# A dense mixture-of-experts stage: weights of the first two experts split during the attention before it, and four smaller reorderings

### Which function is being tuned?

```python
def _L1_ffn_ref(x, Wr, Wi, bi, Wo, bo):      # B*S tokens, H=192, F=768, E=8, TOP_K=2
    xf = x.reshape(-1, x.shape[-1])
    router_logits = jnp.einsum('th,eh->te', xf, Wr)
    topk_vals, topk_idx = jax.lax.top_k(router_logits, TOP_K)
    routing_weights = jax.nn.softmax(topk_vals, axis=-1)
    h = jnp.einsum('th,efh->etf', xf, Wi) + bi[:, None, :]
    h = jax.nn.gelu(h, approximate=False)
    expert_out = jnp.einsum('etf,ehf->eth', h, Wo) + bo[:, None, :]
    ...
    out = jnp.einsum('tk,tkh->th', routing_weights, gathered)
...
h = h + _L1_attn_ref(_layernorm(h, axis=-1), ...)
h = h + _L1_ffn_ref(_layernorm(h, axis=-1), ...)
...
h = h + _L3_ffn_ref(h + _L3_attn_ref(...), ...)   # layer norm, 12-head attention, layer norm, the same 8 experts
```

### What does the change do?

ScalarE and VectorE split w1 and w2 of expert 0 and w1 of expert 1 inside the attention's part of the program: ScalarE right after it has copied the tokens there (`copy(0)`), VectorE after its last instruction of the attention and before the layer norm. The carving of the memory is turned round, so that these buffers lie at its end. The token halves are signalled by four increments in place of one, and the first four hidden tiles are opened with the two products that need only the high token half; the logits are turned after the second tile's. Four bf16 matmuls of `warm` behind the logits go. The first expert's tiles are interleaved otherwise, w1 of expert 2 is split after two gated pairs, w2 of the last expert one pair earlier, and the output biases (`b2`) are multiplied ahead of the last expert's second product instead of after it.

```diff
             rounded = attention_memory.enter_context(nc.sbuf_tensor("rounded", [P, ROUNDED], F32))
         with nc.sbuf_tensor("sparse_mem", [P, SPARSE_COLS], F32) as sparse_mem, nc.sbuf_tensor("sparse_rounded", [P, SPARSE_ROUNDED], F32) as sparse_rounded:
             pass
+        moe_mem = sb("moe_mem", [P, ARENA + ROUNDED - SPLIT_COLS])
         split_mem = sb("split_mem", [P, SPLIT_COLS])
-        moe_mem = sb("moe_mem", [P, ARENA + ROUNDED - SPLIT_COLS])
         staged = sb("staged", [P, TILES * DIM])
...
 
                 group(0)
 
-            def act(self, act):
+            def act(self, act, following):
                 copies, v_sum, v_in = cnt("tokens_copied", self.g0), cnt("v_sum", self.u0[1]), cnt("v_in", self.u0[1])
                 shifted, exped = cnt("shifted", self.u0[0]), cnt("exped", self.u0[0])
...
 
                 copy(0)
+                following.ahead_act(act)
                 value(0, 0)
                 exp(0, 0)
                 value(1, 1)
...
                 nc.tensor.matmul(bank[0:EXPERTS, 6, 0:TOKENS], self.router[:, 0, :], x_split[:, 0, :], start=True, stop=False)
                 nc.tensor.matmul(bank[0:EXPERTS, 6, 0:TOKENS], self.router[:, 1, :], x_split[:, 1, :],
                                  start=False, stop=True).then_inc(cnt("logit_sum").sem, 1)
-                warm(4, 1)
 
             def turn_logits(self, pe):
...
                 s = Carve(split_mem)
-                self.w1_high, self.w1_low = ([s(P, 2, HIDDEN) for _ in range(2)] for _ in range(2))
-
-                self.w2 = [s(P, FT, 2 * DIM) for _ in range(2)]
                 self.hid_high, self.hid_low = ([s(P, FT, TOKENS) for _ in range(2)] for _ in range(2))
                 self.xa_high, self.xa_low, self.xb = (s(P, TOKENS) for _ in range(3))
-
                 self.select, self.gates_T, self.gates_high = s(P, EXPERTS), s(P, TOKENS), s(P, TILES, EXPERTS)
+                self.w2 = [s(P, FT, 2 * DIM) for _ in range(2)][::-1]
+                self.w1_high, self.w1_low = ([s(P, 2, HIDDEN) for _ in range(2)] for _ in range(2))
                 self.gate_parts, self.fold = c(P, TILES, 3 * EXPERTS), c(P, KB)
                 self.y_T = [wide4[:, k * TOKENS:(k + 1) * TOKENS] for k in range(2)]
...
@@ -1571,6 +1570,13 @@
 
             def ahead_act(self, act):
                 self.w1_act(act, 0)
+                self.w2_act(act, 0)
+                self.w1_act(act, 1)
+
+            def ahead_dve(self, dve):
+                self.w1_dve(dve, 0)
+                self.w2_dve(dve, 0)
+                self.w1_dve(dve, 1)
 
             def meanwhile_act(self, act):
                 preload(ACT.Gelu)
...
+                def part(e, f, products):
+                    n, own = FT * e + f, slice(f * P, (f + 1) * P)
+                    high, low = self.w1_high[e % 2], self.w1_low[e % 2]
+                    pairs = [(high[:, 0, own], self.xa_high), (low[:, 0, own], self.xa_high), (high[:, 0, own], self.xa_low),
+                             (high[:, 1, own], self.xb), (low[:, 1, own], self.xb)]
+                    for i in products:
+                        w, x = pairs[i]
+                        last = nc.tensor.matmul(bank[:, n % 4, 0:TOKENS], r32(w), r32(x), start=(i == 0), stop=(i == len(pairs) - 1))
+                    return last
+
+                def opening():
+                    halves = cnt("x_halves", 4 * q)
+                    pe.wait_ge(w1_low.sem, w1_low.done(0))
+                    pe.wait_ge(halves.sem, halves.done(0))
+                    for f in range(OPENED):
+                        pe.wait_ge(h_ready.sem, h_ready.done(f - 4))
+                        part(0, f, (0, 1))
+                        if f == 1:
+                            self.turn_logits(pe)
+                    pe.wait_ge(halves.sem, halves.done(3))
+                    for f in range(OPENED):
+                        part(0, f, (2, 3, 4)).then_inc(h_sum.sem, 1)
+
                 def first(e, tiles=range(FT)):
                     if e >= EXPERTS:
                         return
-                    high, low = self.w1_high[e % 2], self.w1_low[e % 2]
                     pe.wait_ge(w1_low.sem, w1_low.done(e))
                     for f in tiles:
-                        n, own = FT * e + f, slice(f * P, (f + 1) * P)
...
                         pe.wait_ge(h_ready.sem, h_ready.done(n - 4))
-                        for i, (w, x) in enumerate(pairs):
-                            last = nc.tensor.matmul(bank[:, n % 4, 0:TOKENS], r32(w), r32(x), start=(i == 0), stop=(i == len(pairs) - 1))
-                        last.then_inc(h_sum.sem, 1)
-                        if n == 1:
-                            self.turn_logits(pe)
+                        part(e, f, range(5)).then_inc(h_sum.sem, 1)
                         if n == TURN_GATES_AT:
                             turn_gates()
                         if n == SPREAD_GATES_AT:
...
 
+                def turn_biases():
+                    pe.wait_ge(h_ready.sem, h_ready.done(FT * EXPERTS - 1))
+                    for t in range(TILES):
+                        nc.tensor.matmul(bank[0:ROWS[t], t, 0:DIM], logits_T[:, t * P:t * P + ROWS[t]], self.b2, start=True, stop=False)
+
                 def turn_back():
                     parts = [(t, slice(t * P, t * P + ROWS[t]), own, y, turned) for t in range(TILES)
                              for own, y, turned in ((slice(0, KA), self.y_T[0], ident), (slice(KA, DIM), self.y_T[1], self.fold))]
-                    for t in range(TILES):
-                        nc.tensor.matmul(bank[0:ROWS[t], t, 0:DIM], logits_T[:, t * P:t * P + ROWS[t]], self.b2, start=True, stop=False)
                     pe.wait_ge(cnt("acc_in").sem, cnt("acc_in", 2 * q).done(1))
                     for t, tokens, own, y, turned in parts:
                         last = nc.tensor.matmul(bank[0:ROWS[t], t, own], y[:, tokens], turned, start=False, stop=(own.stop == DIM))
@@ -1647,13 +1672,18 @@
                             last.then_inc(cnt("back_sum").sem, 1)
 
                 self.logits_pe(pe)
-                pe.wait_ge(cnt("x_halves").sem, cnt("x_halves", q).done(0))
-                first(0)
+                opening()
+                first(0, range(OPENED, FT))
                 first(1)
                 for e in range(EXPERTS):
+                    if e == EXPERTS - 1:
+                        turn_biases()
                     for j in range(FT // 2):
                         second(e, j)
-                        first(e + 2, (2 * j, 2 * j + 1))
+                        if e == 0:
+                            first(2, ((), range(4), (4, 5))[j])
+                        else:
+                            first(e + 2, (2 * j, 2 * j + 1))
                     if e + 2 < EXPERTS:
                         spread_gates(e + 2)
                 turn_back()
...
 
             def act(self, act):
-                self.w1_act(act, 1)
                 self.logits_act(act, self.router_bias)
                 for e in range(EXPERTS):
                     for f in range(FT):
@@ -1676,17 +1705,13 @@
                                              bias=self.b1[:, n:n + 1]).then_inc(self.h_ready.sem, 1)
                         if e and f % 2 and f // 2 < ROUNDED_BY_ACT:
                             self.round_act(act, e - 1, f // 2)
-                        if f == 1 and e >= 3:
+                        if f == 1 and e >= 2:
                             self.w2_act(act, e - 1)
                     if e == 0:
 
                         act.wait_ge(cnt("exp_in").sem, cnt("exp_in", self.r).done(0))
                         nc.scalar.activation(self.ex, self.ex, ACT.Tanh, scale=0.5).then_inc(cnt("exp_out").sem, 1)
-                    if e == 0:
-                        self.w2_act(act, 0)
                     self.w1_act(act, e + 2)
-                    if e == 0:
-                        self.w2_act(act, 1)
                 self.w2_act(act, EXPERTS - 1)
                 for j in range(ROUNDED_BY_ACT):
                     self.round_act(act, EXPERTS - 1, j)
...
                     xa, xb = x_split[:, 0, :], x_split[0:KB, 1, :]
-                    ch.step(V.tensor_copy(self.xa_high.bitcast(F32R), xa))
-                    ch.step(V.tensor_copy(self.xb[0:KB].bitcast(F32R), xb))
-                    ch.settle()
-                    ch.step(V.tensor_tensor(self.xa_low.bitcast(F32R), xa, self.xa_high, ALU.subtract))
-                    ch.step(V.tensor_tensor(self.xb[KB:].bitcast(F32R), xb, self.xb[0:KB], ALU.subtract))
-                    ch.settle()
-                    dve.sem_inc(cnt("x_halves").sem, 1)
+                    halved = cnt("x_halves", 4 * self.q)
+                    V.tensor_copy(self.xa_high.bitcast(F32R), xa).then_inc(halved.sem, 1)
+                    V.tensor_copy(self.xb[0:KB].bitcast(F32R), xb).then_inc(halved.sem, 1)
+                    dve.wait_ge(halved.sem, halved.done(1))
```

(66 more changed lines are left out.)

### What did one profiled run look like?

One profiled execution on the slowest core, in us unless ns is written; L12 is line 12 of the kernel. 1 busy time (PEld: TensorE's weight loads), 2 busy tenths in 40 slices (PEclk: granted clock), 3 DMA queues, 4 the chain that ended last, 5 costly groups with the idle time before them and its releaser, 6 DMA issues.

```text
span 629.5 us, 9138 instructions; the slowest of 8 cores (626.6 to 629.5 us)
## 1 busy us (share of the span) xinstructions
PE 522.1 (83%) x3319; PEld 401.6 (64%) x3319; DVE 441.2 (70%) x811; ACT 334.2 (53%) x697; POOL 123.2 (20%) x151
## 2 busy tenths in 40 slices
PE   2736589179998999898676698997999999989996
PEld 2413277135657999856464544995577857679995
DVE  1377976575747998756699966676576355689985
ACT  0566664522466787357556421654255344677771
POOL 0000000031600000037277722001173225000000
PEclk9955699688999999997678699998999999999999
DMA  8999999999300554400000000695000000005100
GB/s 250 338 344 341 344 343 343 343 334 341 108 2 2 176 176 176 175 2 1 1 0 1 1 1 0 187 327 189 0 3 2 3 0 1 1 11 182 73 1 16
DMA packets 9422, 80.82 MB, mean 128 GB/s; under 512 B 1281, under 2 KB 1826, under 8 KB 2466
## 3 DMA queue, kind: packets, MB, share of 16 engines
q1 hardware_dynamic: 9378, 80.23, 37.5%
HBM read 80.00 MB, written 0.23 MB: 127 GB/s over the span
## 4 chain that ended last, share of the span: by engine, by line
PE 56%; DVE 25%; ACT 6%; DMA 5%; issue 4%; DVEq 1%; POOL 1%; ACTq 0%; SPq 0%; PEldq 0%; POOLq 0%; PEld 0%
PE bank L1632 8%; PE bank L1598 8%; PE bank L309 7%; DMA slot<-in_wte 3%; DVE arena L2551 3%; PE bank L1278 3%; DVE wte_parts L489 3%; PE bank L720 2%; PE bank L709 2%; DVE wide L1742 2%; PE bank L1875 2%; PE bank L686 1%; PE bank L1871 1%; PE bank L1886 1%; PE bank L417 1%
## 5 line engine op out<-in xcount | busy, mean ns | idle before, releaser
L309 PE MATMUL bank<-resident 128*128 128x512 bf16 (+1 forms) x358 | 95.1, 400 | 28.6 <-POOL rounded L2178 10.8
L309 PEld LDWEIGHTS bank<-resident 128*128 128x128 bf16 x358 | 34.2, 104 | 71.9 <-issue 24.1
L1632 PE MATMUL bank<-split_mem 128*128 128x304 f32 x480 | 73.6, 302 | 7.7 <-DVE split_mem L1563 3.9
L1598 PE MATMUL bank<-split_mem 128*128 128x304 f32 x480 | 74.9, 304 | 1.0 <-ACT wide L1675 1.0
L1632 PEld LDWEIGHTS bank<-split_mem 128*128 128x128 f32 x480 | 68.4, 188 | 9.1 <-DVE split_mem L1563 4.8
L1598 PEld LDWEIGHTS bank<-split_mem 128*128 128x128 f32 x480 | 69.0, 188 | 1.8 <-ACT wide L1675 1.5
L461 ACT ACTIVATE slot<-slot 128x896 f32<-128x896 f32 x45 | 42.1, 938 | 7.9 <-DMA slot<-in_wte 7.9
L489 DVE TENSOR_REDUCE wte_parts<-slot 128x3 f32<-128x2688 f32 x12 | 35.3, 2950 | 13.2 <-DMA slot<-in_wte 13.2
L1753 DVE TENSOR_TENSOR split_mem<-wide,split_mem 128x608 fp32r<-128x608 f32 x48 | 37.9, 790 | 9.5 <-ACT split_mem L1664 8.9
L2192 POOL TENSOR_TENSOR arena<-arena 128x608 f32<-128x608 f32 x24 | 35.8, 1491 | 24.8 <-DVE arena L2539 15.5
L2551 DVE TENSOR_TENSOR_SCAN arena<-arena,bank 128x304 f32<-128x304 f32 x48 | 35.0, 770 | 4.3 <-ACT arena L2429 2.3
(11 more groups left out here) (385 smaller groups left out, 1150.7 us busy)
## 6 DMA issues: line engine op xcount, KB each, us to landing
slot<-in_wte SPq DMA_DIRECT2D x27, 1344.0 KB, 14.4
slot<-in_experts SPq DMA_DIRECT2D x24, 1344.0 KB, 7.9
late<-in_late SPq DMA_DIRECT2D x1, 3360.0 KB, 27.7
late<-in_wo SPq DMA_DIRECT2D x1, 1728.0 KB, 14.8
slot<-in_wte SPq DMA_DIRECT2D x3, 448.0 KB, 9.5
rest<-in_rest SPq DMA_DIRECT2D x1, 1281.0 KB, 12.6
arena<-in_patches SPq DMA_DIRECT2D x1, 912.0 KB
arena<-in_w_emb SPq DMA_DIRECT2D x1, 576.0 KB
```

The lines of the kernel that those rows point to most:

```text
L309: nc.tensor.matmul(bank[:, b, first:], constants[:, 0:P], constants[:, first:], start=True, stop=True)
L1598: last = nc.tensor.matmul(bank[:, n % 4, 0:TOKENS], r32(w), r32(x), start=(i == 0), stop=(i == len(pairs) - 1))
L1632: last = nc.tensor.matmul(bank[:, y, 0:TOKENS], r32(w2[:, f, own:own + P]), r32(x), start=(e == 0 and f == 0 and i in (0, 3)), stop=(e == ...
```

### What were the times without the change?

| what | before |
|---|---|
| time, median of 3 runs | 635.62 us (634.26 to 636.0) |
| the profiled execution | 631.23 us, its span 629.5 us on the slowest core (626.6 to 629.5) |
| mean granted TensorE clock, cores | 0.904 to 0.912 |
| busy: TensorE, VectorE, ScalarE, GpSimd | 83%, 70%, 53%, 20% of the span |

### What was predicted before the run?

TensorE, busy 42.00 of 42.00 us, was taken to bound the dense stage's middle, leaving gains at its ends: 1.2 + 2.4 + 0.5 = 4.1 us a stage, 8.2 for two, 7.8 taken for imperfect overlap: 627.8 us, between 623.8 and 631.8.

### What happened to the run time?

New time over old: 0.9936, so faster.

| | before | after |
|---|---|---|
| median of 6 runs | 634.78 us (634.24 to 636.0) | 631.68 us (628.12 to 641.17) |
| ratio after / before | | 0.9936, 95% interval 0.9911 to 0.9961 |
| profiled execution, span of the slowest core | 631.23, 629.5 us | 628.27, 626.5 us |
| span, median of the 8 cores | 628.0 us | 625.5 us |

The kernel became about 4 us faster (634.78 x 0.0064), with an interval of 2.5 to 5.6 us; the run of 641.17 us, in which one die ran at a lower clock, is left out of the ratio. The predicted time was 627.8 us, 7.8 us under the 635.62 us known then.

A forecast was written before the change was run, and what follows sets the result against it.

The forecast's parts named there:

- the largest term: Start of expert 0's second product in a dense stage: 2.4 of 3.8 us of TensorE waiting won back.
- a VectorE that becomes the limit: Middle of the dense stage: VectorE sets the pace instead of TensorE, leaving the kernel at about 632 us.
- The moved work is free: Attention: moved splits, 4.1 us on ScalarE (idle 9.48) and 4.9 us on VectorE (idle 8.16), stay off the path.
- The forecast way to a slower kernel: Attention: ScalarE blocks on weights or is needed earlier, its 4.1 us enter the path: 640.4 us; slower had 0.04.
- Opening: Dense stage start: first matmul freed from VectorE's w1 split, four warming matmuls dropped; 1.2 us a stage with some loss.
- The four warming matmuls: Opening, ahead of the experts: they take 0.97 us and go, as experts can begin on the high half alone.
- The 0.6 us from ending the stage before sooner: Opening: without the VectorE piece holding the first matmul, the token turn would allow a start about 0.6 us earlier.
- First second product: Expert 0's second product: 1.9 us wait on hidden split, 1.9 us on w2's low part; 2.4 of 3.8 us back.
- close behind: Steady middle of a dense stage: VectorE busy 38.68 us beside TensorE's 42.00 of 42.00 us.
- may reach TensorE: Expert 1: VectorE's 1.75 and 1.4 us of splitting may hold up TensorE.
- End: After the last matmul: biases take 1.11 us beside needed copies of 0.5 us; moving them wins 0.5 us a stage.

### Why was the prediction half right: the direction and the places held, the largest term was too big?

The change made the kernel about 4 us faster (ratio 0.9936, interval 0.9911 to 0.9961); 7.8 us were forecast, and the time of 631.7 us lies inside the range of 623.8 to 631.8 us by 0.1 us, which is luck. The prediction also named what came true: a VectorE that becomes the limit would leave about 632 us. It had this in the steady middle of the stage, where it did not happen, and not in the opening, where it did.

**Main cause.** At full clock a dense stage (from the end of the attention's last output to the end of the stage's last addition) went from 86.5 to 84.7 us and from 86.9 to 84.9 us, 3.8 us in all. Half of that is the weights of the first two experts, split during the attention: alone on the kernel before they took 1.9 us off the two stages, and the kernel's time went to 0.9968 of the time before (2.0 us). The other half is the rest of the change: measured with the splits put back into the stage and the clock held up, it took 1.85 us off. The clock does not let the second half stand by itself. The changed kernel with the splits put back took 1.0019 of the time before, nothing gained: TensorE's clock went to 1.2 GHz for 3.4 to 6.8 us in 15 of 16 core-stages (a stage on one core), 0.1 to 3 us after TensorE's wait of 1.9 us ahead of the first second product (a second wait of 1.3 us follows). With seven matmuls that nobody reads in the wait of 1.9 us it did so in 1 of 16, and the kernel went from 1.0019 to 0.9969 (their intervals, 0.9996 to 1.0042 and 0.9939 to 1.0000, just overlap; the stages' own lengths, 87.0 and 88.4 us against 85.6 and 86.2 us in the median core of one profile each, taken on two chips, do not). Between the kernel before and the changed one the clock counts for little: 12 of 16 core-stages had a fall before and 4 after, but one cost 0.66 us before and 1.3 us after, so that of the 4.1 us that the two stages gained in the mean of the cores some 0.3 us is clock.

**The moved work is free: right.** The prediction put ScalarE's 4.1 us and VectorE's 4.9 us into idle time of the attention. The attention took 32.9 us in the first layer and 27.7 us in the last, from the copy of its tokens to its last output, on every core at full clock and in both kernels. A fall of the clock made the first 34.6 us on two cores before and four after; that does not follow the moved splits, as with them put back it was three cores in one kernel and seven in the other. The timeline of the changed kernel shows ScalarE waiting for expert 1's weights until 152.80 us (about 153 was forecast) and still idle for 2.46 us before its next attention work:

```profile
152.80 1.48 ACT L1540 ACTIVATE split_mem<-slot 128x1536 fp32r<-128x1536 f32 x1 [1.42 <-DMA slot<-in_experts]
156.74 0.37 ACT L845 ACTIVATE arena<-bank,rest 114x128 f32<-114x128 f32 x1 [2.46 <-PE bank L687]
```

The forecast way to a slower kernel, ScalarE blocked there, did not come about.

**Opening, forecast 1.2 us a stage: 0.8 and 0.7.** The first expert matmul starts 7.5 us after the attention's last output instead of 8.35 (8.0 for 8.7 in the second stage). The four warming matmuls gave 0.7 us of it. The 0.6 us from ending the stage before sooner did not come: the router's matmuls start 0.1 us earlier. The chain of the changed kernel names TensorE itself (its own sequencer, 1.39 us) as the last to arrive: it still runs four other warming matmuls behind the token turn.

```profile
184.88 1.39 PEldq L2630
...
186.46 0.67 PE bank L1451 x2
```

With VectorE's w1 split put back ahead of that point the first expert matmul came 0.1 us later in one stage and not later in the other, so VectorE had held it by 0.1 us at most.

**First second product, forecast 2.4 of 3.8 us of waiting back: 0.5 to 0.8. This is the step that failed.** (The measured size is what is left of 1.8 and 1.95 us a stage after the opening and the end; it takes the opening's gain as passed on in full, which no run shows.) The first second product did start 2.3 and 2.5 us earlier, but the last one ended only 1.3 and 1.5 us earlier: the waits on w2's low part (1.9 us) went, and a wait of 1.4 us on expert 2's w1 and 1.1 us of biases came. The prediction counted TensorE's waits as time to be had one by one. It held VectorE to be "close behind" in the middle, said that VectorE's splitting at expert 1 "may reach TensorE", and put nothing into the sum for it. VectorE is busy 16.2 of 17.0 us from its first gating on. The chain of waits of the kernel before already ran over VectorE there, up to expert 1's second product (L1556 and L1563 are the low parts of w1 and w2, L1632 is the second product):

```profile
199.60 1.67 DVE split_mem L1556
...
206.98 1.67 DVE split_mem L1556
...
210.05 1.34 DVE split_mem L1563 x2
211.44 1.65 PE bank L1632 x10
```

In that stretch its list of work is the limit, and a TensorE wait removed there turns up at the next thing VectorE delivers: taking out the needless wait of 1.4 us on expert 2's w1 (for an empty set of tiles) put 1.1 us of waiting ahead of expert 1's second product and left the stage at 84.7 us. Giving VectorE another order there as well, the low part of expert 1's w2 ahead of expert 3's w1, took 0.7 us off each stage, about as much as that wait became shorter (from 1.1 to 0.5 us). At the end it is the same: the waits ahead of the last expert are VectorE's subtractions, and became 1.1 us of biases without a change of when the last product ends.

**End, forecast 0.5 us: 0.45.** With the biases put back behind the last product the stages took 85.2 and 85.4 us for 84.7 and 84.9 us, and the products ended at the same time. The size and the reason (copies of 0.5 us run beside them) were right.

**The clock was left out of the sum.** The prediction read full clock in the steady middle of the stage on one core of the profile, and had no term for the clock. That core has no fall in either dense stage; the other cores show them already in the kernel before, 0.66 us in each of 12 core-stages. The Trainium skill, page "TensorE: Matmul & The Clock Gate", section "HAM oscillation — how this bites in real kernels", describes matmul groups that start at the lower clock again after a wait for data, and reordering the work so that TensorE stays busy as the cure. These runs agree with it in the direction (15 of 16 falls to 1 of 16, here by filling the idle time), with single waits of no more than 1.9 us.

The wait of 1.4 us for an empty set of tiles belongs here too. The changed kernel waits 1.2 us (0.8 in the second stage) and then 1.4 us, less than 2 us apart. It had a fall in 4 of 16 core-stages, and with the biases put back at the end in 6 of 16; the two kernels without the 1.4 us wait had none in 32.

What stays open: why the same opening gives a fall in some cores and none in others, and how much of the spread of the times is the clock of the stages that were not changed.

### What carries over to other kernels?

Where two engines are nearly as busy as each other, price a removed wait by the work list of the engine that releases it: if that engine is never idle in the stretch, the wait only moves to its next delivery, and what wins is taking work off its list (moving it into an earlier stage where it idles) or changing its order. Look at the granted clock of all cores, not of the slowest alone, in the microseconds after each wait of the matmul engine: a wait of 1.9 us cost up to another 2.4 us a stage here (88.4 us against 85.95 us; another wait of 1.3 us followed it), and useless matmuls in it took that back. A wait that stands ahead of a loop is paid even if the loop is empty (1.4 us here); taken out, it left the stage as long as it was at full clock, and no fall of the clock was seen in the two kernels without it.

### What did the runs show of the hardware?

In the dense stages at full clock the eight cores agree within 0.1 us over 85 us. The lower clock comes in stretches of 3.4 or 6.8 us, which begin after TensorE has waited in the opening. A single 3.4 us stretch cost 0.66 us in the kernel before and 1.3 us in the changed kernel, and the traces show why: where the lower clock makes TensorE late, it waits less afterwards. In the kernel before the wait of 0.6 us ahead of expert 1's second product, present in the cores without a fall, is gone in those with one; the changed kernel has no such wait left. With the splits put back a stretch that began 20.4 us after the attention output shortened the next wait from 1.4 to 0.3 us and cost 0.2 us; those that began at 23.0 us, as that wait ended, cost 1.4 us or more. The same 3.4 us hit the first attention on some cores of either kernel, which then took 34.6 instead of 32.9 us.
